# A perceiver block on one core: context in SBUF order, another order of loads and of the first products, and warm-up matmuls

**Profile.** The page is one execution under the profiler, slowest core; times in us unless marked ns, Lnnn a source line. Parts: engine busy times, 40 slices in busy tenths (PEclk is TensorE's granted clock), DMA queues, the critical chain, the costliest instruction groups (busy, mean ns, idle before and its releaser), DMA issues.

```text
span 270.0 us, 5049 instructions
## 1 busy us (share of the span) xinstructions
PE 250.2 (93%) x1888; PEld 212.8 (79%) x1888; DVE 151.7 (56%) x362; ACT 135.4 (50%) x263; POOL 56.8 (21%) x72
## 2 busy tenths in 40 slices
PE   3999898999999999979999869999999999999994
PEld 2876656356356569978999869999999999999983
DVE  0722433445435749749684614666666666666672
ACT  1133305143052465996945805666666666666630
POOL 5100000000000000001007873622222222222240
PEclk9999999999999999999999979999999999999999
DMA  7999999999998999980802434999999999950142
GB/s 223 386 365 386 404 408 367 336 393 382 360 347 287 350 239 282 428 350 5 311 4 82 78 76 68 346 362 354 352 350 352 367 362 345 362 238 19 40 137 78
DMA packets 32898, 74.12 MB, mean 275 GB/s; under 512 B 5832, under 2 KB 25552, under 8 KB 30576
## 3 DMA queue, kind: packets, MB, share of 16 engines
q1 hardware_dynamic: 31616, 71.12, 75.9%
q0 software_dynamic: 1264, 2.76, 2.8%
HBM read 67.56 MB, written 6.32 MB: 274 GB/s over the span
## 4 chain that ended last, share of the span: by engine, by line
PE 68%; DVE 11%; ACT 9%; issue 4%; DMA 4%; POOL 3%; DVEq 0%; POOLq 0%; ACTq 0%
PE psum L507 60%; POOL slot_x_dram L468 3%; PE psum L733 3%; PE psum L589 2%; DMA squares<-squares_dram 1%; ACT L909 1%; DMA xrow<-slot_x_dram 1%; PE psum L755 1%; ACT hraw L909 1%; DMA slot_x_dram<-xn,rows_of 1%; DVE stats L992 1%; DVE xn L999 1%; ACT whi L892 1%; ACT prob L848 1%; DVE hlo L1144 1%
## 5 line engine op out<-in xcount | busy, mean ns | idle before, releaser
L507 PE MATMUL psum<-xrowT,ring 128*128 128x128 f32 x480 | 58.3, 275 | 0.0
L507 PEld LDWEIGHTS psum<-xrowT,ring 128*128 128x128 f32 x480 | 56.2, 192 | 0.0
L1280 DVE TENSOR_TENSOR slot_hlo<-slot_h,slot_hhi 128x512 fp32r<-128x512 f32 x30 | 21.2, 706 | 33.0 <-ACT slot_hhi L961 32.9
L1261 DVE TENSOR_TENSOR dlo<-ring,dhi 128x1024 fp32r<-128x1024 f32 x30 | 36.7, 1224 | 4.6 <-ACT dhi L933 4.6
L959 ACT ACTIVATE slot_h<-psum 128x512 f32<-128x512 f32 x30 | 17.9, 598 | 40.7 <-PE psum L507 40.7
L507 PE MATMUL psum<-dhi,slot_hhi 128*128 128x256 f32 x120 | 36.5, 304 | 0.6 <-DVE slot_hlo L1280 0.5
L507 PE MATMUL psum<-dhi,slot_hlo 128*128 128x256 f32 x120 | 33.9, 283 | 0.0
L507 PE MATMUL psum<-dlo,slot_hhi 128*128 128x256 f32 x120 | 33.9, 282 | 0.0
L492 POOL DMA_INDIRECT results_dram<-y_rows,result_row x13 | 21.3, 1642 | 59.5 <-DVE y_rows L1300 59.3
L933 ACT ACTIVATE dhi<-ring 128x1024 fp32r<-128x1024 f32 x30 | 31.2, 1041 | 0.0
L457 POOL TENSOR_TENSOR rstd<-veps,neghalf 128x1 f32<-128x1 f32 x8 | 4.5, 568 | 111.7 <-DVE veps L994 111.7
(11 more groups left out here) (187 smaller groups left out, 443.9 us busy)
## 6 DMA issues: line engine op xcount, KB each, us to landing
ring<-experts_dram SPq DMA_DIRECT2D x15, 2048.0 KB, 8.3
ctx<-ctx_dram SPq DMA_DIRECT2D x8, 1536.0 KB
ctxT<-ctxT_dram SPq DMA_DIRECT2D x4, 2048.0 KB, 11.1
ctxT<-ctxT_dram SPq DMA_DIRECT2D x4, 1154.0 KB, 13.7
raw<-experts_dram SPq DMA_DIRECT2D x2, 2048.0 KB, 10.3
slot_x_dram<-zeros SPq DMA_DIRECT2D x1, 1920.0 KB, 16.2
xrow<-slot_x_dram SPq DMA_DIRECT2D x15, 128.0 KB, 7.2
squares<-squares_dram SPq DMA_DIRECT2D x1, 1285.0 KB, 15.4
```

Of the source, the lines that this page charges most:

```text
L507: return pe.matmul(out, lhsT, rhs, start=first, stop=last)
L1261: dve.tensor_tensor(dlo[b % 2][:, steps, :], ring[b][:, steps, C * P:STEP_W], dhi[b % 2][:, steps, :].bitcast(F32), ALU.subtract).then_inc ...
L1280: dve.tensor_tensor(slot_hlo[:, half, :], slot_h[:, half, :], slot_hhi[:, half, :].bitcast(F32), ALU.subtract).then_inc(slot_hlo_ready, 1)
```

**Timings so far.**

- median of 3 runs: 271.96 us (271.0 to 272.92)
- profiled execution: 271.8 us, span of its trace 270.0 us
- busy in the span: PE 93%, DVE 56%, ACT 50%, POOL 21%
- moved by DMA: 74.12 MB, mean 275 GB/s
- mean granted clock of PE: 0.994 of 2.4 GHz

**Task.**

```python
x = x + xattn(layernorm(x), ctx, ctx)     # softmax(q k^T / 16) v, then Wo; all with biases
x = x + attn(layernorm(x))                # causal self-attention in each batch
x = x + ffn(layernorm(x))                 # 2 shared experts, and the 2 best of 8 routed ones
```

**Patch.** The host lays the context out as SBUF wants it: for each pair and partition, everything that one load puts there is contiguous in DRAM (ctxT start: 16 KB to a partition, ctxT rest: 9 KB, ctx: 24 KB, in SBUF two runs of 12 KB). ctxT becomes two tiles, start and rest. A pair's ctx is two loads in place of four, so `weigh` counts 32 in place of 64. x is loaded ahead of the first squares; ctxT of pair 1 goes ahead of ctx of pair 0. DVE sets `sm` to zero at its start, and PE takes eight 128x128 f32 matmuls of zeros into a PSUM bank that is free then, before it waits for the squares. `EARLY_W` goes: scores of pair 1 come ahead of the whole sum of pair 0. The arithmetic on the data is the same.

```diff
-EARLY_W = (5, 0, 0)
+WARM = 8
...
-        early = EARLY_W[t]
...
-                  *([("W", t, 0, early)] if early else []),
...
-                  ("W", t, early, early + 2), *chain("probT"), ("exp", t + 1, 2), ("exp", t + 1, 3),
-                  ("W", t, early + 2, early + 4), *chain("z", "norm3"), ("W", t, early + 4, KT)]
+                  ("W", t, 0, 2), *chain("probT"), ("exp", t + 1, 2), ("exp", t + 1, 3),
+                  ("W", t, 2, 4), *chain("z", "norm3"), ("W", t, 4, KT)]
...
-                ctxT[i] = sb(f"ctxT{i}", [P, 2, C, KV], F32, phase1)
+                ctxT[i] = (sb(f"ctxT{i}_start", [P, 2, C, 2 * BANK], F32, phase1),
+                           sb(f"ctxT{i}_rest", [P, 2, C, KV - 2 * BANK], F32, phase1))
...
+            sp.dma_start(xs[:, :, :], x_d.rearrange("(t p) d -> p t d", p=P)).then_inc(x_in, 16)
             sp.dma_start(squares[:, 0:2], squares_d[:, 0:2]).then_inc(query_squares_in, 16)
-            sp.dma_start(xs[:, :, :], x_d.rearrange("(t p) d -> p t d", p=P)).then_inc(x_in, 16)
...
+                for half, part in enumerate((ctxT_start_d, ctxT_rest_d)):
+                    sp.dma_start(ctxT[t % 2][half][:, :, :, :], part[t]).then_inc(ctxT_in[t % 2][half], 16)
...
+                sp.dma_start(ctx[t % 2][:, :, 0:KT - 1, :], ctx_d[t]).then_inc(ctx_in[t % 2], 16)
+                sp.dma_start(ctx[t % 2][0:KREM, :, KT - 1, :], ctx_rest_d[t]).then_inc(ctx_in[t % 2], 16)
...
+            load_ctxT(1)
             load_ctx(0)
-            load_ctxT(1)
...
+            pe.wait_ge(warm_ready, 1)
+            for _ in range(WARM):
+                mm(bank(CHAIN, 0, P), sm[:, :], sm[:, :], True, True)
...
-                    pe.wait_ge(ctx_in[t % 2], 64 * (t // 2 + 1))
+                    pe.wait_ge(ctx_in[t % 2], 32 * (t // 2 + 1))
...
+            dve.memset(sm[:, :], 0.0).then_inc(warm_ready, 1)
             dve.wait_ge(x_in, 16)
...
+    ctx = a["ctx_1024"].reshape(T, 2, KV, D)
+    whole = (KT - 1) * P
+    ctxT = ctx.reshape(T, 2, KV, C, P).transpose(0, 4, 1, 3, 2)
...
+        "ctx_dram": ctx[:, :, :whole].reshape(T, 2, KT - 1, P, D).transpose(0, 3, 1, 2, 4),
+        "ctx_rest_dram": ctx[:, :, whole:].transpose(0, 2, 1, 3),
+        "ctxT_start_dram": ctxT[..., :2 * BANK],
+        "ctxT_rest_dram": ctxT[..., 2 * BANK:],
```

More of the change, by code:

```diff
@@ L98, in plan, with build @@
     return order
-def build(nc, x_d, ctx_d, ctxT_d, squares_d, cols_d, rows_d, experts_d, out_d, slot_x_d, notes_d, results_d):
+def build(nc, x_d, ctx_d, ctx_rest_d, ctxT_start_d, ctxT_rest_d, squares_d, cols_d, rows_d, experts_d, out_d, slot_x_d, notes_d, results_d):
     with ExitStack() as whole:
@@ L258, in build @@
         pool_own, dve_own = sem("pool_own"), sem("dve_own")
-        bcast_ready = sem("bcast_ready")
+        bcast_ready, warm_ready = sem("bcast_ready"), sem("warm_ready")
         fold_ps, fold_act, fold_dve = sem("fold_ps"), sem("fold_act"), sem("fold_dve")
@@ L568, in scores @@
                 s = scols(ch)
+                at = slice(s.start - ch // 2 * 2 * BANK, s.stop - ch // 2 * 2 * BANK)
                 for c in range(C):
@@ L571, in scores @@
                         ins = mm(psum[b * SQ:(b + 1) * SQ, s], qT[:, c, t * P + b * SQ:t * P + (b + 1) * SQ],
-                                 ctxT[t % 2][:, b, c, s], c == 0, c == C - 1)
+                                 ctxT[t % 2][ch // 2][:, b, c, at], c == 0, c == C - 1)
                 ins.then_inc(scores_ps, 1)
@@ L1345 @@
     squares = np.concatenate([squares, beside[:, :, None]], axis=2)
+    ctx = a["ctx_1024"].reshape(T, 2, KV, D)
+    whole = (KT - 1) * P
+    ctxT = ctx.reshape(T, 2, KV, C, P).transpose(0, 4, 1, 3, 2)
     arrays = {
         "x_in_dram": a["x"].reshape(N, D),
-        "ctx_dram": a["ctx_1024"],
-        "ctxT_dram": a["ctx_1024"].transpose(0, 2, 1),
+        "ctx_dram": ctx[:, :, :whole].reshape(T, 2, KT - 1, P, D).transpose(0, 3, 1, 2, 4),
+        "ctx_rest_dram": ctx[:, :, whole:].transpose(0, 2, 1, 3),
+        "ctxT_start_dram": ctxT[..., :2 * BANK],
+        "ctxT_rest_dram": ctxT[..., 2 * BANK:],
         "squares_dram": squares.reshape(7, C, P, D + 1).transpose(2, 0, 1, 3),
```

**Outcome.** The kernel now needs 0.62% less time.

The changed kernel takes 270.47 us (median of 20 runs, 269.8 to 273.52); the kernel before, timed in turn with it, 272.33 (20 runs, 271.0 to 273.87). The ratio is 0.9938, 95% interval [0.992, 0.9956]: 1.7 us faster (1.2 to 2.2). Forecast were 269.4 and a gain of 2.4, range 268.0 to 271.7. The profiled execution took 270.38 us, its span is 268.6: 1.4 less on both counts than the profiled execution of before.

A forecast was written before the change was run, and what follows sets the result against it. The first stage was taken as a race of PE and loads: PE bound before, ctx 0's landing after. PE's 3.6 us less 1.2 for loads gave 2.4: 271.8 - 2.4 = 269.4 us, range 268.0 to 271.7.

The forecast's parts named there:

- the landing of ctx 0: First stage: the first weighing waits for all of ctx 0, forecast to land at 35.4 us.
- the stage end: Start of pair 1's probability transposes: forecast at 41.3 us, 2.4 us sooner than 43.67.
- The opening: PE's work from fold to q matmuls: 4.48 us at fast paces for 8.83; scores 0 at 14.95, 2.5 us sooner.
- rival 1: Opening: clock rises only at fold's end, fold costs 3.58 us; stage end 41.9, 1.8 sooner, total 270.0; chance 0.22.
- the wait of 1.1 us ahead of the first weighing: Expected sign in the timeline: PE idle about 1.1 us before summing pair 0, released by a load.
- x first: Opening loads: x lands at 4.7 us, its chain ends at 9.4; fold starts at 6.1 in place of 4.70.
- Warm-up: Eight zero matmuls before fold, 3.7 us of idle PE time, to bring fast paces: fold 1.79 us.
- Scores 1 ahead of sum 0: First stage: PE's waits of 0.80 and 0.25 us go; PE's bound falls from 43.67 to 40.1, 3.6 us.
- Layout: Context loads in larger pieces run at about 418 GB/s; ctx 0 lands at 35.4 us instead of 37.0.
- Rival 2: Context loads: nothing from the layout, ctx 0 at 37.0 us, stage end 42.9, total 271.0; chance 0.12.
- Behind it: After the first stage: later loads and work keep the lead to the end; effect put at nothing.
- the prediction's 1.5 us: PE's wait near 157 us lowers the clock, costing some 1.5 us; it can fall out or grow by about that.

The follow-up runs named there:

- e5: Changed kernel with the query squares loaded ahead of x again, zeros kept: 270.68 us, ratio to before 0.9937.
- e3: Changed kernel with the old order (ctx 0 ahead of ctxT 1) and five k tiles ahead of scores 1: 271.75 us, ratio to before 0.9967.
- e1: Changed kernel with the context laid out in DRAM as before, four loads of ctx for a pair: 271.59 us, ratio to before 0.9962.
- e7: Changed kernel with 14 unused identity matmuls on PE where it waits near 152 us: 268.86 us, ratio to before 0.9878.
- e6: Changed kernel with eleven matmuls of zeros at the start in place of eight: 270.68 us, ratio to before 0.9948.
- e8: Changed kernel with 11 matmuls of zeros at the start and 14 unused identity matmuls near 152 us: 268.63 us, ratio to before 0.9852.
- e9: Changed kernel with 11 zero matmuls, 14 identity matmuls near 152 us, and ctx loaded in two halves with own semaphores: 267.43 us, ratio to before 0.9827.
- e2: Kernel before with the new layout alone (old order, squares first, no zeros): 271.90 us, ratio to before 0.9977.
- e4: Changed kernel without the eight matmuls of zeros, their wait and the memset: 271.10 us, ratio to before 0.9954.
- e10: Kernel before with the new order alone (ctxT 1 ahead of ctx 0, whole sum 0 behind scores 1): 271.19 us, ratio to before 0.9966.
- e11: Kernel before with 14 unused identity matmuls near 152 us alone: 270.86 us, ratio to before 0.9953.

**Why the prediction came out as it did.**

The bound (the landing of ctx 0), the stage end and the range were right. The opening was not: it took rival 1's course, and the wait of 1.1 us ahead of the first weighing, a sign of the forecast, is not there in the changed kernel's trace. The gain was put at 2.4 us and is 1.7, close to rival 1's 1.8, but not by its sum: rival 1 had 1.8 at the stage end, where 2.29 came, and 0.9 went behind it. The prediction's steps in turn:

*x first:* x's statistics begin at 4.72 (4.7 forecast), fold at 6.01 (6.1). Right; and e5 shows that the choice makes no difference to the time.

*Warm-up:* mis-sized. Fold's price in the profiled execution is 3.46, not 1.79, and scores 0 start 1.4 us late: rival 1's course (q 12.8 and scores 0 16.7 by its working, 12.62 and 16.36 measured). With eight zeros the pace rose ahead of fold in e3 and e5, at its end in the changed kernel, e1 and e7; with eleven ahead of fold in e6 and within it in e8 and e9 (fold to columns 1.84, 1.97 and 2.35 us). Without zeros it never rose by the end of fold in five traces (before, e2, e4, e10, e11). By the rule of the Trainium skill, "TensorE: Matmul & The Clock Gate", Part 1, that the monitor runs free of the kernel's start, the case was to alternate between executions, and these traces agree with it, though each is of another kernel. The miss cost next to nothing: the forecast had PE wait 1.1 us for ctx 0, and the slow fold used that time up. e6, with the early rise, stands 0.56 us ahead at the stage end, and that is its ctx 0, landing at 35.01 for 35.57; e8, with the early rise too, begins the first weighing at 35.81, later than the changed kernel.

*Scores 1 ahead of sum 0:* right. By e10 and e3 the order carries 1.0 to 1.4 of the 2.29 us at the stage end (estimates, above), and e6 and e8 show that ctx 0 is next in line.

*Layout:* ctx 0's landing was right (35.57 for 35.4), the part of it that I gave to the layout was too large. I had ctx 0 at 37.0 with the old pieces; e1 and e10 have it at 36.3 and 36.4. So the new order alone lets it land 0.6 sooner than the last load of before, and the layout some 0.7 sooner again, not 1.6. In the old order the layout brings the last load, ctxT 1, 1.1 us forward (e2, 35.84 for 36.98): its worth hangs on the order. The order's part shows in the loads from 17 to 20 us (291 GB/s before and 301 in e11, 361 in e10); why that stretch is slow in the old order stays open. The price per byte was well chosen: 418 GB/s forecast, 416 to 419 measured in the changed kernel's trace, 428 and 430 in e6's. Rival 2 is out by the landings. The stretch of ctx 0 itself, 28 to 34 us, ran at 387 GB/s in pieces of 1 KB (e1) and at 416 in pieces of 12 KB. The Trainium skill, "DMA: Bandwidth & Descriptors", section Specifications, has pieces from 512 B on at line rate; the measurement differs from it by 7%, and decides.

That the stage end came out (41.3 forecast, 41.38 measured) is thus in part luck: the slow fold fell into time that PE was to wait, and the order gave ctx 0 the 0.6 us that the layout did not.

*Behind it:* the term that was off. I put it at nothing. All up to 151.6 us kept the lead, as forecast; behind that 0.9 us went: 0.3 to the load of the first slot's rows, 0.2 to the lowered clock, 0.4 to DVE's adds beside POOL's. The last does not belong to the change: e5, which has the change but for the order of the first two loads, has DVE's 2.21 us of before, while e2 and e10, without most of it, have 2.62, and e6 3.18. From its issue to PE's start the load of xrow takes 4.16 us here and 3.83 before, and 3.69 to 4.24 in the other eleven traces; what sets it stays open. All of these losses but the clock's lie where the chain of waits has left PE: in a load behind POOL's scatters, and on DVE at the end. The wait's clock is the larger uncertainty, as the prediction's 1.5 us said: of the changed kernel's 20 runs 14 have a mean granted clock of 0.992 to 0.994 (median 270.37) and 6 of 0.987 (271.87). In the traces of e3 and e10, at 0.987, the clock stands near 0.50 from about 155 to 162 us, twice as long as in the earlier trace rows; that of e5, at 0.987 too, has one fall of 3.4 us there and one in the opening. Which of these the six runs had is not shown.

At 0.992 to 0.994 alone the changed kernel (270.37, 14 runs) is 1.0 us ahead of e1 (271.41, 6 runs): more for the layout than the ratios show, but of few runs and without an interval.

**What to carry to other kernels.**

Work out both bounds of a stage, PE's and the last load's: what one step wins beyond the other bound is lost, and an error in it is free. Where a load has become the bound, look at what the wait asks for before its bytes per second: here two halves with two semaphores took a wait of 1.3 us away, and the better layout some 0.7. A lead won early must still pass every later wait, and a single wait of 3.4 to 4.0 us can lower the clock behind it: some matmuls of no use there were worth 1.3 to 1.6 us, nearly as much as the whole change.

**What the runs showed of the hardware.**

- In the nine traces without a fill PE waits 3.4 to 4.0 us for xrow, and the clock falls to 0.50 in each; the stretch behind the wait takes 3.92 us in the changed kernel and 2.39 in e7. With 28 matmul instructions of no use in the wait the clock stayed at 1.00 in all four traces (e7, e8, e9, e11), and 28 of the 30 runs of these kernels have a mean of 0.998 or more. In e5 two waits of 1.1 and 1.3 us, with little work between them, were followed by a clock of 0.50 too (11.1 to 14.5 us).
- With the same 3.8 us of zeros ahead of nearly the same opening the pace doubled ahead of the fold (e3) or only at its end (changed kernel, e1, e7).
- An add of 128x256 on DVE that starts before POOL's first add on the same tile takes 0.42 to 0.43 us, and one that starts after it 0.83 to 1.0, in all 13 traces. Two of the four start after it in the changed kernel, one in that before.
